# Pipelining attention and a shared expert over 64 tiles of 128 tokens instead of 16 chunks of 512

### What is the reference?

```python
kx  = modulated_linear(x, s, k_aff_w, k_aff_b, k_w, k_b)        # per-sequence weights, 256x256
kx  = kx.reshape(B, N, 16, 16)                                  # 16 heads of 16, q = k = v = kx
A   = softmax(einsum('bnhd,bnjd->bnhj', kx, kx) / sqrt(16))     # among the 16 heads of ONE token
out = einsum('bnhj,bnjd->bnhd', A, kx).reshape(B, N, F)
y   = modulated_linear(out, s, o_aff_w, o_aff_b, o_w, o_b)
# feed-forward part on y
logits = y @ router_w.T                                         # 16 experts, top 1
routed_in = y * sigmoid(top logit)
expert_sum = (up * silu(gate)) @ down_proj[expert]              # 256 -> 2x256 -> 256
shared = silu(y @ sh_gate.T) * (y @ sh_up.T) @ sh_down.T        # 256 -> 2x1024 -> 256
return x + shared + expert_sum
```

### What does the change do?

The first stage becomes a pipeline over 64 tiles of 128 tokens. In one period the shared expert of tile `i`, the second half of the attention of tile `i + 1` and the first half of that of tile `i + 2` are interleaved. The shared expert has the tokens as the stationary operand and the weights moving: gate and up come in one product of 512 columns for each of four groups `g` of 256 hidden columns, the hidden rows are then turned by TensorE (`shared_turn`, two transposes a group), split by ScalarE and VectorE, and the down product moves 256 columns and gives rows directly, so `turn_rows` goes. The output projection of the attention is a plain float32 product of 128 tokens and no longer split in three. GpSimd waits in each tile for the first hidden group and then sends one scatter of token numbers; only the last chunk sends four in a row. The token numbers are advanced in a step of their own (`next_ids`), after the scatters of the chunk have landed.

```diff
--- before.py
+++ after.py
...
 NMOD = 6
 ROUTED = TOKENS // P + EXPERTS
 LEAD = 7
...
-        wo_hi = sb("wo_hi", [P, KT, F], F32R)
+        wo = sb("wo", [P, KT, F])
         turner = sb("turner", [P, 2 * (P + EXPERTS)])
 
 
-        gate_hi = sb("gate_hi", [P, JT, KT, P], F32R)
-        up_hi = sb("up_hi", [P, JT, KT, P], F32R)
+        gu_hi_w = sb("gu_hi_w", [P, KT, G, 2 * F], F32R)
+        gu_lo_base = -(-nc.sbuf_base // 32) * 32
+        gu_lo_w = sb("gu_lo_w", [P, KT, G, 2 * F], F32R)
         down_hi = sb("down_hi", [P, JT, F], F32R)
         down_lo = sb("down_lo", [P, JT, F], F32R)
-        gu_base = -(-nc.sbuf_base // 32) * 32
...
                 pool.wait_ge(sem("weights_hi"), 3 * (n + 1))
                 js = slice(n * JT // SPLITS, (n + 1) * JT // SPLITS)
-                for whole, hi, lo in ((whole_gate, gate_hi, gate_lo), (whole_up, up_hi, up_lo)):
-                    nc.gpsimd.tensor_tensor(lo[:, js, :, :].rearrange("p j k o -> p k j o"), whole[:, :, js, :],
-                                    hi[:, js, :, :].bitcast(F32).rearrange("p j k o -> p k j o"), ALU.subtract)\
+                for h, whole in ((0, whole_gate), (1, whole_up)):
+                    half = slice(h * F, (h + 1) * F)
+                    nc.gpsimd.tensor_tensor(gu_lo_w[:, :, n, half], whole[:, :, n * F:(n + 1) * F],
+                                    gu_hi_w[:, :, n, half].bitcast(F32), ALU.subtract)\
                         .then_inc(sem("weights_lo"), 1)
                 nc.gpsimd.tensor_tensor(down_lo[:, js, :], whole_down[:, js, :], down_hi[:, js, :].bitcast(F32),
                                 ALU.subtract).then_inc(sem("weights_lo"), 1)
 
-            pool.wait_ge(sem("wo_hi_ready"), 1)
-            nc.gpsimd.tensor_tensor(wo_lo[:, :, :], whole_wo, wo_hi[:, :, :].bitcast(F32), ALU.subtract)\
-                .then_inc(sem("wo_lo_ready"), 1)
+            pool.wait_ge(sem("wkb_ready"), 1)
             for n in range(SPLITS):
                 weight_low(n)
 
-            def scatter_ids(f):
+            def scatter_ids(f, paced=True):
 
                 wait(pool, "slot_ready", f + 1)
                 for t in range(TILES):
+                    if paced:
+                        wait(pool, "hid_ready", G * (TILES * (f + 1) + t) + 1)
                     pool.indirect_dma_start(slot_table[:, :], bass.IndirectOffsetOnAxis(slot[:, t:t + 1], 0),
                                             tokid[:, t:t + 1], None, bounds_check=TABLE - 1, oob_is_err=False)\
                         .then_inc(sem("slots_out"), 16)
 
-            with pool.Fori(0, NCHUNK) as f:
+            with pool.Fori(0, NCHUNK - 1) as f:
                 scatter_ids(f)
+            scatter_ids(NCHUNK - 1, paced=False)
 
             def gather(g, u):
...
-                if t == 0 and ffn_on:
-                    wait(pe, "ys_ready", TILES * it)
-
+            def gram(m):
+
+                wait(pe, "keysum_ready", m + 1)
+                wait(pe, "s_taken", m)
                 pe.sem_inc(sem("products_passed"), 1)
                 for pr in range(PAIRS):
                     for q in range(Q):
...
-
-                pe.wait_ge(sem("banks_set"), 2)
-
-                wait(pe, "probT_ready", TILES * it + t + 1)
-                wait(pe, "o_taken", TILES * it + t)
+            def attend(n):
+
+                wait(pe, "probT_ready", n + 1)
+                wait(pe, "val_ready", n + 1)
+                wait(pe, "o_taken", n)
+                pe.sem_inc(sem("products_passed"), 1)
                 for pr in range(PAIRS):
                     for q in range(Q):
                         last = mm(ps_o[32 * q:32 * q + HEADS, 32 * pr:32 * pr + 32],
-                                  probT[32 * q:32 * q + 32, t % 2, 32 * pr:32 * pr + HEADS],
-                                  val[32 * q:32 * q + 32, t % 2, 32 * pr:32 * pr + 32],
...
+                wait(pe, "yT_ready", n)
                 for k in range(KT):
                     last = nc.tensor.transpose(ps_t[:, k * P:(k + 1) * P], att[:, k * P:(k + 1) * P], ident)
                 last.then_inc(sem("turn_done"), 1)
 
-            def out_linear(it):
-                wait(pe, "aT_lo_ready", TILES * (it + 1))
+            def out_linear(n):
+                wait(pe, "aT_ready", n + 1)
                 for o in range(KT):
-                    bk = (ps_k, ps_t)[o]
                     cols = slice(o * P, (o + 1) * P)
                     for k in range(KT):
-                        mm(bk[:, :], wo_hi[:, k, cols], aT_hi[:, k, :], start=(k == 0), stop=False)
-                        mm(bk[:, :], wo_hi[:, k, cols], aT_lo[:, k, :], start=False, stop=False)
-                        last = mm(bk[:, :], wo_lo[:, k, cols], aT_hi[:, k, :], start=False, stop=(k == KT - 1))
-                    last.then_inc(sem("y_done"), 1)
-
-            def product(bk, hi, lo, j, f):
-
+                        last = mm(ps_t[:, cols], wo[:, k, cols], aT[:, k, :], start=(k == 0), stop=(k == KT - 1))
+                last.then_inc(sem("y_done"), 1)
+
...
-            def chunk(it, att_on, ffn_on, first_ffn=False):
-
-                f = it - 1
-                for j in range(JT):
-                    if ffn_on:
-                        if j == 0:
-                            route_in(f)
-                            if not first_ffn:
-                                turn_rows(f - 1)
-                        shared_gate(f, j)
-                    if att_on and j > UP_FIRST:
-                        narrow_products(it, j, ffn_on)
-                    if ffn_on:
-                        shared_up(f, j)
-                    if att_on and j <= UP_FIRST:
-
-                        narrow_products(it, j, ffn_on)
-                    if ffn_on:
-                        if j == 1:
-                            route_rank(f)
-                        if j >= 1:
-                            shared_out(f, j - 1)
-                    if att_on:
-                        if j == 0:
-                            project(it, j)
-                        if 2 <= j <= TILES + 1:
-                            attend(it, j - 2)
-                        if 3 <= j <= TILES + 2:
-                            turn(it, j - 3)
-                if att_on:
-                    out_linear(it)
-                if ffn_on:
-                    shared_out(f, JT - 1)
+            def shared_in(i, par, g):
+
+                if g == 0:
+                    wait(pe, "y_lo_ready", i + 1)
+                wait(pe, "hid_ready", G * i + g - 1)
+                for k in range(KT):
+                    for n, (a, w) in enumerate(((y_hi, gu_hi_w), (y_hi, gu_lo_w), (y_lo, gu_hi_w))):
+                        last = mm(ps_gu[g % 2][:, :], a[:, par, k, :], w[:, k, g, :],
+                                  start=(k == 0 and n == 0), stop=(k == KT - 1 and n == 2))
+                last.then_inc(sem("gu_done"), 1)
+
+            def shared_turn(i, g):
+
+                wait(pe, "hid_ready", G * i + g + 1)
+                wait(pe, "hid_lo_ready", G * i + g)
+                for j in range(JG):
+                    last = nc.tensor.transpose(ps_h[:, j * P:(j + 1) * P], hid[:, g % 2, j * P:(j + 1) * P], ident)
+                last.then_inc(sem("hT_done"), 1)
+
+            def shared_out(i, g):
+
+                wait(pe, "hid_lo_ready", G * i + g + 1)
+                if g == 0:
+                    wait(pe, "base_ready", i)
+                for j in range(JG):
+                    for n, (a, w) in enumerate(((hid_hi, down_hi), (hid_hi, down_lo), (hid_lo, down_hi))):
+                        last = mm(ps_acc[:, 0:F], a[:, g % 2, j, :], w[:, JG * g + j, :],
+                                  start=(g == 0 and j == 0 and n == 0), stop=(g == G - 1 and j == JG - 1 and n == 2))
+                last.then_inc(sem("down_done"), 1)
+
+            def period(i, par, b, now=True, after=True, attend_on=True, project_on=True, rank_of=None):
+
+                n, m = i + 1, i + 2
+                if now:
+                    shared_in(i, par, 0)
+                if after:
+                    shared_turn(i - 1, G - 1)
+                if project_on:
+                    project(m, b + 1, par)
+                if attend_on:
+                    attend(n)
+                if after:
+                    shared_out(i - 1, G - 2)
+                if now:
+                    shared_in(i, par, 1)
+                    shared_turn(i, 0)
+                if attend_on:
+                    turn(n)
+                if after:
+                    shared_out(i - 1, G - 1)
+                if rank_of is not None:
+                    route_rank(rank_of)
+                if now:
+                    shared_in(i, par, 2)
+                    shared_turn(i, 1)
+                if attend_on:
+                    out_linear(n)
+                if project_on:
+                    gram(m)
+                if now:
+                    shared_out(i, 0)
+                if attend_on:
+                    route_in(n, project_on)
```

(276 more changed lines are left out.)

594 lines of the change are left out of this document (209 added, 385 removed).

### Where does the old version spend its time?

One profiled execution on the slowest core, in us unless ns is written; L12 is line 12 of the kernel. 1 busy time (PEld: TensorE's weight loads), 2 busy tenths in 40 slices (PEclk: granted clock), 3 DMA queues, 4 the chain that ended last, 5 costly groups with the idle time before them and its releaser, 6 DMA issues.

```text
span 1436.0 us, 51817 instructions
## 1 busy us (share of the span) xinstructions
PE 1212.7 (84%) x20920; PEld 966.8 (67%) x20921; DVE 994.9 (69%) x2033; ACT 681.7 (47%) x1145; POOL 265.0 (18%) x252
## 2 busy tenths in 40 slices
PE   2587888787979898888888897989797997999996
PEld 1466667666757676667766675767576776788875
DVE  5865756766766766676776675767576776788885
ACT  2143535453535454545453544444444545666663
POOL 4010101000000010101010101010101017777775
PEclk9787989898989998989998999999898999999999
DMA  4111212121212121212121202021201044444442
GB/s 162 55 39 39 67 40 68 39 69 39 69 39 68 40 69 39 69 39 69 40 68 39 69 32 68 32 68 32 68 18 61 3 96 126 124 138 143 143 134 59
DMA packets 74994, 96.23 MB, mean 67 GB/s; under 512 B 19708, under 2 KB 58912, under 8 KB 74788
## 3 DMA queue, kind: packets, MB, share of 16 engines
q1 hardware_dynamic: 62388, 63.57, 13.9%
q0 software_dynamic: 12400, 29.42, 6.9%
HBM read 58.76 MB, written 36.29 MB: 66 GB/s over the span
## 4 chain that ended last, share of the span: by engine, by line
PE 71%; issue 15%; DVE 5%; DMA 5%; POOL 2%; SPq 1%; ACT 0%; another core or an unknown queue 0%; POOLq 0%; ACTq 0%; DVEq 0%
PE bank L548 9%; PE bank L549 8%; PE bank L550 8%; PE bank L501 6%; PE bank L515 6%; PE bank L573 5%; PE bank L487 4%; PE bank L575 4%; PE bank L574 4%; PE bank L703 4%; PE bank L716 2%; PE bank L598 2%; DMA out_rows<-sb_arena,sb_idx 2%; DMA sb_idx<-slot_table 2%; PE bank L529 1%
## 5 line engine op out<-in xcount | busy, mean ns | idle before, releaser
L383 POOL DMA_INDIRECT slot_table<-sb_tokid,sb_slot x64 | 63.0, 984 | 1066.1 <-DVE sb_slot L1137 989.0
L802 ACT ACTIVATE sb_hid_hi<-sb_arena 128x512 fp32r<-128x512 f32 x128 | 80.9, 632 | 225.5 <-PE bank L575 211.5
L1072 DVE TENSOR_TENSOR sb_arena<-bank,sb_silu 128x512 f32<-128x512 f32 x128 | 88.3, 690 | 112.8 <-PE bank L550 110.2
L501 PE MATMUL bank<-sb_arena 32*16 32x32 f32 x8192 | 97.4, 196 | 68.5 <-issue 57.5
L501 PEld LDWEIGHTS bank<-sb_arena 32*16 32x16 f32 x8192 | 82.4, 94 | 99.2 <-issue 97.9
L762 ACT ACTIVATE sb_arena<-sb_arena 128x512 f32<-128x512 f32 x64 | 40.4, 631 | 224.6 <-DVE sb_arena L1020 218.6
L1077 DVE TENSOR_TENSOR sb_hid_lo<-sb_arena,sb_hid_hi 128x512 fp32r<-128x512 f32 x128 | 86.0, 672 | 79.7 <-ACT sb_hid_hi L802 79.6
L515 PEld LDWEIGHTS bank<-sb_arena 32*16 32x16 f32 x8192 | 78.9, 92 | 66.5 <-issue 66.0
L515 PE MATMUL bank<-sb_arena 32*16 32x32 f32 x8192 | 90.2, 194 | 38.1 <-issue 37.2
L797 ACT ACTIVATE sb_silu<-bank 128x512 f32<-128x512 f32 x128 | 76.5, 598 | 96.7 <-PE bank L550 80.8
L548 PE MATMUL bank<-sb_y_hi,sb_gate_hi 128*128 128x512 f32 x256 | 119.8, 468 | 0.2 <-DVE sb_y_lo L1064 0.2
(11 more groups left out here) (155 smaller groups left out, 2785.2 us busy)
## 6 DMA issues: line engine op xcount, KB each, us to landing
sb_arena<-in_xT SPq DMA_DIRECT2D x16, 512.0 KB, 3.4
sb_base<-in_x SPq DMA_DIRECT2D x16, 512.0 KB, 4.1
routed_rows<-sb_ys SPq DMA_DIRECT2D x16, 512.0 KB, 5.1
y_rows<-sb_ys SPq DMA_DIRECT2D x16, 512.0 KB, 6.4
routed_rows<-sb_base SPq DMA_DIRECT2D x16, 512.0 KB, 3.0
sb_e_gu<-in_gate_up SPq DMA_DIRECT2D x15, 512.0 KB, 4.5
sb_e_down<-in_down SPq DMA_DIRECT2D x16, 256.0 KB, 5.6
sb_demod_b<-demod_rows SPq DMA_DIRECT2D x15, 256.0 KB, 4.9
```

Source lines behind the costliest of these rows:

```text
L501: last = mm(ps_s[32 * q:32 * q + HEADS, 32 * pr:32 * pr + 32], keysum[32 * q:32 * q + 32, HEADS * pr:HEADS * (pr + 1)], keyT[32 * q:32 * q ...
L1072: v.tensor_tensor(hid[:, :], ps_up[:, :], silu[:, :], ALU.mult).then_inc(sem("hid_ready"), 1)
```

### What were the times without the change?

| | |
|---|---|
| time, median of 3 runs | 1433.19 us (1429.46 to 1442.18) |
| span of the profiled execution | 1436.0 us |
| TensorE matmul busy | 1212.7 us (84%) |
| TensorE weight load busy | 966.8 us (67%) |
| VectorE busy | 994.9 us (69%) |
| ScalarE busy | 681.7 us (47%) |
| GpSimd busy | 265.0 us (18%) |
| granted TensorE clock, mean | 0.923 |

### What was expected?

TensorE was taken to bound the first stage. About 80 us saved over 62 tiles and 15 at the start, less 10 at the end and 30 for clock drops, gave about 55 us less: 1378 us, range 1305 to 1450.

### What happened to the run time?

New time over old: 0.926, so faster.

The new kernel takes 1332.93 us against 1431.33 us, as medians of four runs, with a ratio of 0.926 (95% interval 0.918 to 0.934), so 7.4% faster. The span of the profiled execution is 1327.4 us against 1436.0 us.

A forecast was written before the change was run, and what follows sets the result against it.

The forecast's parts named there:

- That TensorE bounds the first stage, and that its stretches without a semaphore are late instruction supply: First stage: a chunk takes 72.5 us against 53 us of estimated TensorE work; idle time inside dense bursts read as late supply.
- That they would shrink because the dense bursts of small attention products are spread: Attention in the loop: a tile's two bursts spread over some 16 us instead of about 6, so supply falls behind less.
- TensorE's work with what the change adds, about 59 us for four tiles at the full clock: First-stage loop: transposes, narrower down products and output projection, less removed work, add 5 to 7 us a chunk.
- The waiting of TensorE for the softmax and the hidden rows, 2 us a tile: After gram: softmax and hidden-group chain of 7 us against 5 us of TensorE work between, so about 2 us a period.
- The saving by tile: First-stage loop: 16 to 17.5 us a tile, likeliest 16.8, against 18.1; 62 tiles save about 80 us.
- The clock drops from new waits, 30 us: First-stage loop: clock drops caused by the new waits take back some 30 us of the saving.
- The start, 15 us saved: Ahead of the loop: shared expert begins after attention of two tiles instead of four, saving about 15 us.
- The end, 10 us lost: Behind the loop: list of tiles and first gathers follow the last tile closely, costing about 10 us.
- the likeliest case: Whole kernel: 1378 us, about 55 us less; faster 0.72, same 0.10, slower 0.18.

### Why the predicted time was near, and its main reason wrong

The main cause of the 98 us: TensorE's loop body became short enough that nothing in it is fetched again. The kernel before wrote one chunk out, about 2,470 products and weight loads, and fetched them again in each pass (190 packets on the instruction queue in all, 12 in one chunk). The new one loops over two tiles, about 1,320, and fetched 31 packets in the whole run, none of them between 183 and 940 us, inside the loop. With nothing changed but a body of four tiles written out, the new kernel took 1444.3 us, with 192 packets, instead of 1332.9: the whole gain. The second cause is that GpSimd sends one scatter of token numbers in each tile: with four in a row, as before, the new kernel took 1395.0 us, at 31 packets. Both undone took 1515.7 us, so four kernels make a table (us):

| new kernel | one scatter a tile | four in a row |
|---|---|---|
| two tiles in the loop body | 1332.9 | 1395.0 |
| four tiles in the loop body | 1444.3 | 1515.7 |

The short body is worth 111 and 121 us, the spread scatters 62 and 71. The new order of work on its own is 5.5% slower than the kernel before; the two together turn that into 7.4% faster.

Point by point, against a forecast of 1378 us:

- **That TensorE bounds the first stage, and that its stretches without a semaphore are late instruction supply: right for the larger part.** They took 81 us of 600 before and 2.2 us of 550 after. With four scatters in a row in both, they took 15.2 us of 400 with two tiles in the loop body and 43.5 with four. The 15.2 us come with nothing fetched again, and what they are made of stays open. The clock went with them: the granted clock was 0.91 from 100 to 1140 us before and 1.00 from 100 to 1040 us after.
- **That they would shrink because the dense bursts of small attention products are spread: wrong, and this is the step that failed.** The bursts did move apart: their starts lie 7.4 to 8.2 us apart after (from 703.69 to 726.83 us of the span), and 3.0 to 12.0 before (from 736.37 to 769.57 us). But with the order of work left as the new kernel has it and only the body lengthened, the gain was gone. With the bursts in their old places but half as long, so that the body fell to about 1,450, the old kernel dropped 204 us, of which an estimated 76 are left-out work. What decides in the new kernel is whether its loop is fetched again. The nested loop stood in the diff, and the prediction did not read it. The bursts are not shown to be without a part: with half-length bursts a body of about 1,620 was fetched again, 114 packets in the run, and the stretches without a semaphore were only 6.4 us of 400, while TensorE waited 29.3 us for VectorE. The Trainium skill, in "Runtime: NRT & Kernel Launch", section "Instruction fetch mechanics", says that TensorE's instruction memory holds 2,048 instructions and is refilled in blocks of 256, or 16 KiB, and that a taken branch whose target is outside the current two-page window forces a fetch. The traces agree on the block (3.11 MB in 190 packets, 16 KB each). They differ on the window: the loop of about 1,320 products and loads is longer than two blocks, and nothing in it was fetched again. They leave the 2,048 open. The body of four tiles, about 2,640, took 12 packets a pass, and by the block that the Trainium skill gives that is an estimated 3,070 instructions, some 400 of them waits and the like. With those, the body of about 1,620 that was fetched again comes near 2,048 itself. The same section of the Trainium skill says that kernels prefer full unrolling for this reason; here the measurement decides the other way, since unrolling from two tiles to four cost 111 us.
- **The scatters had no term in the sum.** The prediction does not name them. Sent one in each tile instead of four in a row, they are worth 62 us, more than half as much as the loop body.
- **TensorE's work with what the change adds, about 59 us for four tiles at the full clock: near.** Four tiles take 62.4 us by the steady timeline, all at the full clock, with about 2 us of waiting in them.
- **The waiting of TensorE for the softmax and the hidden rows, 2 us a tile: oversized.** It measured 0.4 us in the mean (15.4 us in 38 waits, 0.5 us the longest). The other tiles' products cover nearly all of it, so the pace is 15.6 to 15.8 us a tile where 16.8 was likeliest. The saving by tile also started from one chunk of 72.5 us; the mean was 71.5.
- **The clock drops from new waits, 30 us: did not come.** Waits of 0.48 us left the granted clock at 1.00.
- **The start, 15 us saved: undersized.** The first shared-expert product comes at 47.5 us instead of 83.0, so 35.5 us were saved.
- **The end, 10 us lost: right in size, 9.5 us more to the first routed product,** but incomplete. Within the last period TensorE also waits 5.95 us for VectorE, which does the list of tiles ahead of the sum that frees the bank, and 2.14 us for the last low part.

The time came out 45 us under the likeliest case and inside the range of 1305 to 1450 us. That it was so near is luck in part: the gain in the loop was put down to a cause that did not make it, the spread scatters and 20 us of the start were missing among the gains, and losses were put in that did not come.

### What carries over to other kernels?

Read the instruction queue before anything else where TensorE has idle time without a semaphore: a count that grows with each pass of the loop (here 12 packets a chunk, 190 in the run) means that the body is fetched again, and a shorter body, by an inner loop, can be worth more than a better order. Indirect scatters that are off the path by every wait can still stall TensorE; price them by moving them, in the kernel at hand, because a like spreading gained 62 us in the new loop and cost 33 us in the old one. Undo such parts one at a time: the order of work, which was most of this diff, lost time by itself.

### What did the runs show of the hardware?

- A TensorE loop of about 1,450 products and weight loads ran 14 passes with 22 instruction packets in the whole run, and one of about 1,320 with 31. One of about 1,620 left 114 in 14 passes. Bodies of about 2,470 and 2,640 took 12 packets a pass. The packets are 16 KB.
- A run of four indirect scatters of 128 numbers, about 1 us each on GpSimd, is followed in most chunks by stalls of TensorE without a semaphore, in loops that fetch nothing again (31 and 22 packets) as well. In the new loop with four in a row those of 0.6 us and more ran up to 5.3 us and ended 9 to 17 us behind the first scatter. Single scatters 15.6 us apart left one stall there, of 1.7 us, in 56 tiles. What the stalls are made of stays open: the traces name no engine and no transfer for them, and neither the number of scatters nor their size was varied.
- In that loop with four in a row, stalls of 4.4, 5.3 and 2.8 us were followed by products at 1.2 GHz (0.79 and 0.63 us a product where 0.40 is usual). Over the 5 us after a stall of 2.3 us the granted clock was 0.66, and after one of 2.7 us it was 1.00. Waits of 0.48 us in each tile of the new kernel left it at 1.00.
